# A Mamba layer and its feed-forward on one core: the split of the products by C between GpSimd and VectorE, ring depths, paired state copies, and the last 256 rows in two blocks

**Trace summary.** The page is one execution under the profiler, slowest core; times in us unless marked ns, Lnnn a source line. Parts: engine busy times, 40 slices in busy tenths (PEclk is TensorE's granted clock), DMA queues, the critical chain, the costliest instruction groups (busy, mean ns, idle before and its releaser), DMA issues. The chain is left out here.

```text
span 998.6 us, 14509 instructions
## 1 busy us (share of the span) xinstructions
PE 873.8 (88%) x4410; PEld 638.8 (64%) x4410; DVE 901.4 (90%) x1298; ACT 816.5 (82%) x1488; POOL 919.9 (92%) x447
## 2 busy tenths in 40 slices
PE   7398558997999989998999979999899977779896
PEld 3155445676766766676765867677766766657785
DVE  3589999999999999999999999999999999999940
ACT  3887768889689987899698997899798996689744
POOL 2599999999999999999999999999999999999910
PEclk9598779999999999999999999999999999799999
DMA  7345545455445544545444535455445553333200
GB/s 229 118 141 181 175 127 167 153 169 168 147 136 183 176 148 148 184 162 170 148 157 154 199 127 178 150 171 176 156 135 166 161 165 91 82 75 80 72 11 32
DMA packets 87580, 143.96 MB, mean 144 GB/s; under 512 B 11088, under 2 KB 24912, under 8 KB 87504
## 3 DMA queue, kind: packets, MB, share of 16 engines
q1 hardware_dynamic: 87232, 142.53, 44.6%
q10 hardware_dynamic: 272, 0.52, 0.1%
HBM read 138.30 MB, written 4.72 MB: 143 GB/s over the span
## 5 line engine op out<-in xcount | busy, mean ns | idle before, releaser
L452 POOL TENSOR_TENSOR dbu<-du,bbc 128x1024 f32<-128x1024 f32 x224 | 531.1, 2424 | 0.3
L555 ACT ACTIVATE dA<-delta,A 128x512 f32<-128x512 f32 x448 | 299.0, 684 | 73.6 <-DVE gd L780 62.7
L465 POOL TENSOR_TENSOR gg<-h,cbc 128x1024 f32<-128x1024 f32 x112 | 270.5, 2415 | 6.1 <-DVE h L752 3.5
L855 PE MATMUL y<-ident,gd 128*128 128x128 f32 x1152 | 172.2, 280 | 20.2 <-DVE gd L780 19.6
L752 DVE TENSOR_TENSOR_SCAN dA<-dA,dbu 128x512 f32<-128x512 f32 x144 | 170.1, 1214 | 6.2 <-POOL dbu L452 3.0
L855 PEld LDWEIGHTS y<-ident,gd 128*128 128x128 f32 x1152 | 138.9, 145 | 50.3 <-DVE gd L780 28.1
L780 DVE TENSOR_TENSOR gd<-dA,cbc 128x512 f32<-128x512 f32 x252 | 165.0, 677 | 0.0
L844 PE MATMUL pb<-x1T,w 128*128 128x256 f32 x416 | 109.1, 408 | 37.2 <-ACT hid L689 31.6
L752 DVE TENSOR_TENSOR_SCAN h<-dA,dbu 128x512 f32<-128x512 f32 x112 | 133.0, 1209 | 9.5 <-ACT dA L555 9.3
L752 DVE TENSOR_TENSOR_SCAN dA<-dA,state,dbu 128x512 f32<-128x512 f32 x108 | 134.0, 1273 | 4.4 <-ACT dA L555 2.5
L855 PE MATMUL y<-ident,gg 128*128 128x128 f32 x896 | 119.9, 278 | 1.1 <-POOL gg L465 1.1
(11 more groups left out here) (151 smaller groups left out, 1357.2 us busy)
## 6 DMA issues: line engine op xcount, KB each, us to landing
bbc<-bc_rows SPq DMA_DIRECT2D x224, 256.0 KB, 3.7
cbc<-bc_rows SPq DMA_DIRECT2D x224, 256.0 KB, 3.5
xT<-in_xT SPq DMA_DIRECT2D x8, 512.0 KB, 5.3
xz<-in_xT SPq DMA_DIRECT2D x8, 512.0 KB, 5.1
out<-y SPq DMA_DIRECT2D x16, 256.0 KB, 2.5
bbc<-bc_rows SPq DMA_DIRECT2D x32, 128.0 KB, 3.2
cbc<-bc_rows SPq DMA_DIRECT2D x32, 128.0 KB, 3.2
w<-in_w SPq DMA_DIRECT2D x2, 1024.0 KB, 8.5
```

The source lines that it names most:

```text
L452: nc.gpsimd.tensor_tensor(dbu[:, t % DB_RING, :].rearrange("p (a l) -> p a l", a=2), du[:, slot_of(s, 2 * half)], bbc[:, t % B_RING, :].un ...
L465: nc.gpsimd.tensor_tensor(gg[:, j % GG_RING, :].rearrange("p (a l) -> p a l", a=parts), h[:, j % H_RING, :].rearrange("p (a l) -> p a l", ...
L555: nc.scalar.activation(dA[:, i % DA_RING, :], delta[:, slot_of(s, k), b, :], ACT.Exp, scale=A[:, k, n:n + 1]).then_inc(s_da, 1)
L855: step = nc.tensor.matmul(y[:, at[0], at[1]:at[1] + P], src[:, a * width + tb * P:a * width + (tb + 1) * P], ident[:], start=fresh, stop=T ...
```

**Old kernel.**

| | before |
|---|---|
| median of 3 runs | 1000.89 us |
| the profiled execution: its own time | 1000.79 us |
| the profiled execution: span | 998.6 us |
| mean granted TensorE clock | 0.954 |
| POOL (GpSimd) busy | 919.9 us, 92% |
| DVE (VectorE) busy | 901.4 us, 90% |
| PE (TensorE) busy | 873.8 us, 88% |
| ACT (ScalarE) busy | 816.5 us, 82% |

**Reference program.**

```python
def mamba(x):                                   # [4, 1024, 256]
    xi, z = split(x @ in_proj_w.T)              # 512 + 512 channels
    u = silu(causal_conv4(xi) + conv_b)
    dt_low, B, C = split(u @ x_proj_w.T, [16, 32])
    delta = softplus(dt_low @ dt_proj_w.T + 2 * dt_proj_b)
    dA = exp(delta * A)                         # per channel and state, A = -exp(A_log)
    dBu = delta * B * u
    state = dA * state + dBu                    # along the tokens
    y = sum over the 16 states of state * C
    return ((y + u * D) * silu(z)) @ out_proj_w.T

x = layernorm(x + mamba(x))
x = layernorm(x + relu(x @ w1 + b1) @ w2 + b2)  # width 1024
```

**Change tried.**

- POOL_STATES: GpSimd multiplies by C for 6 states in the first half of each unit (it was 7) and for 7 in the second, and which states these are is changed; VectorE has the others.
- The ring of `dbu` is 4 deep (it was 3), that of `gd` 6 deep (it was 4).
- In even units but for the last one, VectorE copies the ends of the two blocks of a step in one instruction where the two lie in neighbouring banks of the ring of `dA`; ScalarE waits for that copy before it writes the first of the two banks again.
- The last 256 rows are taken as two blocks of 128 rows (`FIN_...`) through projection, norm, turn, both feed-forward layers, norm and store, each block with semaphores and PSUM banks of its own; before they were taken as one piece of 256.
- The first layer of the rows before them, those of the last unit but one (second piece), alternates between two PSUM banks.
- The tables of slots are changed throughout.

```diff
-DA_RING, DB_RING, H_RING, GD_RING, GG_RING, B_RING, C_RING = 3, 3, 2, 4, 2, 4, 4
-POOL_STATES = (0, 2, 4, 6, 8, 10, 12), (0, 2, 4, 6, 8, 10, 12)
+DA_RING, DB_RING, H_RING, GD_RING, GG_RING, B_RING, C_RING = 3, 4, 2, 6, 2, 4, 4
+POOL_STATES = (0, 2, 5, 7, 10, 12), (0, 2, 4, 6, 8, 10, 13)
-X_PE, X_ACT = (0, 0, 4, 10), (3, 4, 15, 16)
+X_PE, X_ACT = (0, 0, 5, 10), (4, 5, 15, 17)
-DT_PE, DT_ACT = (29, 33, 37, 41), (35, 36, 36, 38, 39, 39, 44, 44, 47, 48, 49, 49)
+DT_PE, DT_ACT = (29, 30, 39, 39), (35, 36, 37, 40, 40, 40, 44, 47, 48, 44, 47, 48)
-FIRST_X_PE, FIRST_X_ACT = (5, 5, 7, 8), (2, 2, 3, 5)
+FIRST_X_PE, FIRST_X_ACT = (13, 15, 15, 15), (12, 13, 15, 16)
-FIRST_DU_GP = (22, 48, 71, 94)
+FIRST_DU_GP = (25, 50, 69, 91)
-UD_ACT, OPEN_PE, EV_ACT = (-21, 8), 3, (38, 39)
-ACC_VE, ACC_POOL = 1, 4
+UD_ACT, OPEN_PE, EV_ACT = (-8, 0), 3, (38, 39)
+ACC_VE, ACC_POOL = 2, 4
-END_O_PE = ((6, 7), (9, 10), (40, 41), (84, 84))
+END_O_PE = ((8, 8), (10, 11), (40, 41))
...
+FIN_O_PE = (71, 75)
+FIN_E1_ACT = (73, 90)
...
+FIN_F1_PE = (97, 97, 104, 110)
+FIN_F2_PE = (119, 126)
...
+def due_final(s, q, tasks):
+    return [part for part, slot in enumerate(tasks) if QS * (s - LAST) + q == slot]
+
+def neighbours(t):
+    return t // SPU < LAST and 2 * t % DA_RING < DA_RING - 1
...
 KEPT = []
 for step in range(UNITS * SPU):
     of_pool, of_own = KEPT[-1] if KEPT else (0, 0)
-    KEPT.append((of_pool + (keeps_state(step) and on_pool(step)), of_own + 2 * (keeps_state(step) and not on_pool(step))))
+    copies = 1 if neighbours(step) else 2
+    KEPT.append((of_pool + (keeps_state(step) and on_pool(step)),
+                 of_own + copies * (keeps_state(step) and not on_pool(step))))
...
         def f1_bank(w, p, f):
-            if w == LAST:
-                return (pc[:], dA[:, 0, :], dA[:, 1, :], dA[:, 2, :])[f] if p else (pa[:], pc[:])[f % 2]
-            return turn_bank(w, p)
+            if w < LAST - 1:
+                return pb[:]
+            return ((pa[:], pc[:]) if w == LAST else (turn_bank(w, p), pa[:]))[f % 2]
...
+        def final_bank(stage, t):
+            return {"o": (dA[:, 2, :], y[:, 0, :]), "turn": (y[:, 1, :], dA[:, 0, :]),
+                    "f1": (pa[:], pc[:], dA[:, 1, :], dA[:, 2, :]), "f2": (pb[:], y[:, 1, :])}[stage][t]
...
+                    for t in due_final(s, q, FIN_OUT_SP):
+                        sp.wait_ge(s_fy2, t + 1)
+                        sp.dma_start(out_rows[LAST, 1, :, t, :], y2[:, 1, t, :]).then_inc(s_out[1], 16)
...
                                 act.wait_ge(s_cd, own_blocks(old) + 1)
+                                if keeps_state(old // 2) and old % 2 == 0 and neighbours(old // 2):
+                                    act.wait_ge(s_save, kept(old // 2)[1])
...
+                            elif neighbours(t):
+                                if b:
+                                    k, low = KT * n + 2 * half, (i - 1) % DA_RING
+                                    nc.vector.tensor_copy(state[:, k:k + 2].unsqueeze(2),
+                                                          dA[:, low:low + 2, L - 1:L]).then_inc(s_save, 1)
                             else:
...
+                    for t in due_final(s, q, FIN_R1_DVE):
+                        dve.wait_ge(s_fe1, t + 1)
+                        nc.vector.bn_stats(fstats[:, t, :], x1[:, 1, t, :]).then_inc(s_fst1, 1)
+                        dve.wait_ge(s_fst1, t + 1)
+                        nc.vector.bn_aggr(fmv[:, t, :], fstats[:, t, :]).then_inc(s_fvar1, 1)
...
+            def project(out, w, at, groups=range(KT)):
+                for c in groups:
+                    mm(out, zg[:, c, at:at + P], woT[:, c, :], c == 0, False)
+
+            def project_rest(out, w, at):
+                for a in range(MT):
+                    last = nc.tensor.matmul(out[:, a * P:(a + 1) * P], xz[:, w % 2, a, at:at + P], ident[:],
+                                            start=False, stop=a == MT - 1, is_transpose=True)
+                return last
...
+                    for t in due_final(s, q, FIN_O_PE):
+                        out, at = final_bank("o", t)[:, 0:DM], PW + t * P
+                        for b in range(2):
+                            pe.wait_ge(s_gate, 4 * LAST + 3 + b)
+                            project(out, LAST, at, (2 * b, 2 * b + 1))
+                        project_rest(out, LAST, at).then_inc(s_fo, 1)
...
+                    for part in due_final(s, q, FIN_F1_PE):
+                        t, g = divmod(part, 2)
+                        pe.wait_ge(s_fx1T, t + 1)
+                        pe.wait_ge(s_hid, WT * (2 * LAST + 1))
+                        for a in range(4):
+                            for c in range(MT):
+                                at = (4 * g + a) * P
+                                last = mm(final_bank("f1", part)[:, a * P:(a + 1) * P], w1[:, c, at:at + P],
+                                          x1T[:, c, t * P:(t + 1) * P], c == 0, c == MT - 1)
+                        last.then_inc(s_ff1, 1)
```

More of the change, by code:

```diff
@@ L70 @@
[L70 to L77, removed]
@@ new lines @@
+T_PE, T_ACT = (18, 41), ((28, 28, 30), (46, 46, 47))
+F1_PE, F1_ACT = ((25, 28, 29, 30), (43, 44, 50, 55)), ((31, 33, 35, 36), (49, 51, 54, 57))
+F2_PE, R2_DVE = ((33, 33, 33, 34), (57, 57, 58, 60)), ((52, 66), (84, 91))
+POW2_GP, N2_ACT, OUT_SP = (80, 99), ((92, 94, 99), (109, 116, 121)), (96, 123)
+E1_ACT, E2_ACT = (17, 25), (41, 69)
+M1_ACT, M2_ACT = (18, 30), (79, 96)
+END_O_PE = ((8, 8), (10, 11), (40, 41))
+END_E1_ACT = (14, 19, 49)
+END_R1_DVE = ((17, 18), (19, 25), (49, 52))
+END_M1_ACT = (20, 32, 61)
@@ new lines @@
+END_POW1_GP = (22, 34, 66)
+END_N1_ACT = ((21, 22, 23), (36, 38, 39), (66, 67, 69))
+END_T_PE = (15, 38, 63)
+END_T_ACT = ((24, 24, 26), (43, 44, 44), (69, 85, 87))
+END_F1_PE = ((22, 23, 29, 29), (40, 41, 44, 47), (65, 70, 73, 74))
+END_F1_ACT = ((29, 30, 32, 34), (47, 50, 54, 56), (73, 74, 76, 86))
+END_F2_PE = ((34, 34, 34, 34), (54, 58, 59, 59), (76, 88, 90, 96))
+END_E2_ACT = (40, 73, 100)
+END_R2_DVE = ((39, 47), (63, 87), (92, 106))
+END_M2_ACT = (55, 91, 104)
+END_POW2_GP = (73, 114, 117)
@@ new lines @@
+END_N2_ACT = ((72, 82, 87), (103, 114, 116), (118, 118, 123))
+END_OUT_SP = (65, 82, 93)
+FIN_O_PE = (71, 75)
+FIN_E1_ACT = (73, 90)
+FIN_R1_DVE = (79, 80)
+FIN_M1_ACT = (79, 96)
+FIN_POW1_GP = (85, 112)
+FIN_N1_ACT = (90, 97)
+FIN_T_PE = (96, 97)
+FIN_T_ACT = (98, 103)
+FIN_F1_PE = (97, 97, 104, 110)
+FIN_F1_ACT = (106, 108, 113, 115)
+FIN_F2_PE = (119, 126)
+FIN_E2_ACT = (120, 123)
+FIN_R2_DVE = (114, 115)
+FIN_M2_ACT = (123, 123)
+FIN_POW2_GP = (121, 122)
+FIN_N2_ACT = (123, 124)
+FIN_OUT_SP = (102, 107)
@@ L110, in due_rows @@
     for w in (s - 2, s - 1, s):
-        for p in range(2) if 0 <= w < UNITS else ():
+        for p in range(1 if w == LAST else 2) if 0 <= w < UNITS else ():
             if w < LAST - 1:
@@ L313, in build @@
         s_y2 = sem("s_y2")
+        s_fo = sem("s_fo")
+        s_fe1 = sem("s_fe1")
+        s_fst1 = sem("s_fst1")
+        s_fvar1 = sem("s_fvar1")
+        s_feps1 = sem("s_feps1")
+        s_frs1 = sem("s_frs1")
+        s_fnm1 = sem("s_fnm1")
+        s_fx1 = sem("s_fx1")
+        s_ftp = sem("s_ftp")
+        s_fx1T = sem("s_fx1T")
+        s_fx1b = sem("s_fx1b")
+        s_ff1 = sem("s_ff1")
+        s_fhid = sem("s_fhid")
+        s_ff2 = sem("s_ff2")
+        s_fe2 = sem("s_fe2")
+        s_fst2 = sem("s_fst2")
+        s_fvar2 = sem("s_fvar2")
+        s_feps2 = sem("s_feps2")
+        s_frs2 = sem("s_frs2")
+        s_fnm2 = sem("s_fnm2")
+        s_fy2 = sem("s_fy2")
         s_out = [sem(f"s_out{i}") for i in range(2)]
@@ L698, in _ @@
                             normalize(y2[:, p], nm2[:, p], rs2[:, p], s_y2, part - 1)
+                    for t in due_final(s, q, FIN_E1_ACT):
+                        act.wait_ge(s_fo, t + 1)
+                        act.wait_ge(s_tp, 2 * LAST)
+                        nc.scalar.activation(x1[:, 1, t, :], final_bank("o", t)[:, 0:DM], ACT.Copy).then_inc(s_fe1, 1)
+                    for t in due_final(s, q, FIN_E2_ACT):
+                        act.wait_ge(s_ff2, t + 1)
+                        act.wait_ge(s_out[1], 16 * LAST)
+                        nc.scalar.activation(y2[:, 1, t, :], final_bank("f2", t)[:, 0:DM], ACT.Copy).then_inc(s_fe2, 1)
@@ new lines, in _ @@
+                    for t in due_final(s, q, FIN_M1_ACT):
+                        act.wait_ge(s_fvar1, t + 1)
+                        at = t
+                        nc.scalar.activation(nm1[:, 1, t:t + 1], fmv[:, at, 0:1], ACT.Copy, scale=-1.0)
+                        nc.scalar.activation(rs1[:, 1, t:t + 1], fmv[:, at, 1:2], ACT.Identity,
+                                             bias=eps[:, 0:1]).then_inc(s_feps1, 1)
+                    for t in due_final(s, q, FIN_M2_ACT):
+                        act.wait_ge(s_fvar2, t + 1)
+                        at = 2 + t
```

(76 more changed lines are left out.)

63 lines of the change are left out of this document (29 added, 34 removed).

**Estimate beforehand.** The prediction took GpSimd to set the pace in the middle of the kernel, VectorE to bind the last unit and mostly TensorE the end. It summed 10 - 1 + 4 = 13 us, for 988 us, between 979 and 997.

**After the run.** About level: a run takes 0.19% less time than it did.

| | before | after |
|---|---|---|
| median of 13 runs each | 1001.75 us | 999.25 us |
| ratio to before, 95% interval | 1 | 0.9981 (0.9973 to 0.9990) |
| profiled execution, own time | 1000.79 us | 999.26 us |
| its span | 998.6 us | 997.3 us |

A forecast was written before the change was run, and what follows sets the result against it.

The forecast's parts named there:

- GpSimd busy 120.00 of 120 us: Middle of the kernel: GpSimd sets the pace with no idle time before its products, VectorE busy 115.87 of 120 us.
- GpSimd's work: Each of the eight units: one gg product less, 2.45 us of GpSimd, which then needs 118.9 us for a unit.
- VectorE's added products: Each unit: two more gd products of 0.677 us on VectorE, 1.35 us, giving about 117.9 us of work.
- a unit of GpSimd: One unit before: 32 dbu and 14 gg at 2.453 us, four du, four small powers, 121.4 us in all.
- the eleven copies that go: Every second unit: about eleven of VectorE's 36 single-column copies of 147 ns go, 1.6 us, 0.8 as mean over units.
- The step that failed: Units bound by GpSimd: period near 119.8 us, 1.6 us saved in each of about six and a half, 10 us.
- The last unit: Last of the eight units: bound by VectorE, given 1 us of loss.
- The end: Behind the last scan, some 43 us, mostly TensorE: blocks of 128 rows start the first norm earlier, saving 4 us.

**Why 13 us were forecast and 2 came.**

**Main cause: GpSimd was full, but it was not the only limit, and none of the others gave way.** (dbu is GpSimd's product with a row of B, which the scans on VectorE need beside ScalarE's exponentials; a unit is 512 tokens and has two halves of 16 steps.) The forecast read "GpSimd busy 120.00 of 120 us" as "what GpSimd saves, the kernel saves, less what VectorE adds". With one product of GpSimd cut to 16 of each 512 columns in the first half of the seven full units, 15 us of its work, and nothing added elsewhere, the kernel before took 1001.7 us, ratio 1.0001 (0.9989 to 1.0012). With two products of VectorE cut so in the same halves, 7 us of its work, and GpSimd left as it was, it took 1001.3 us. With both engines relieved, in both halves, it took 995.6 us: 5 to 6 us of the 14 that the smaller relief would have given if these two engines were the only limit. By the trace VectorE, busy for 57.9 of 59.2 us in the second half of each unit, set the pace there while dbu lay ready 1 to 6 us ahead; in the first half the two came in level. VectorE relieved in the second half alone was not tried. A row of the first trace told before any run how little a quicker dbu could give by itself: in the whole run VectorE waited 3.3 us for dbu, 9 times. That GpSimd was a limit all the same shows in the kernel before with Silu replaced by Relu, which takes table loads from ScalarE: there the waits for dbu rose to 11.3 us, and the seven full units fell by 1.1 us only.

The Trainium skill (Perfetto Trace Analysis, section "Identifying the Most-Contended Engine") says to find the engine with the highest occupancy and to optimize it first. Here that engine is GpSimd, and lightening it alone gave nothing: with the next engine at 97%, the measurement decides against that rule for this kernel.

**The saved time of GpSimd turned into waiting.** GpSimd's work fell as forecast, by one product of 2.32 us in each unit, and its idle time rose from 0.1 to 2.8 us in a unit; a unit takes 114.4 us where it took 114.2. Half of the new idle time stands in front of a row of B that has not landed (9.1 us in the run). VectorE's added products by themselves are not what ate it: with four of VectorE's products cut to 16 columns in each unit, the changed kernel took 998.8 us, against 999.25; VectorE's scans waited for exponentials the longer, 28.8 us in the run instead of 19.7.

**Part of the gain was held by ScalarE's late exponentials.** VectorE waits 8 us in 360 for ScalarE's exponentials, before and after. With Silu replaced by Relu, which takes some 12 of 14 table loads out of a unit, the changed kernel fell to 994.5 us and its seven full units by 6.4 us; the same edit took 1.1 us off those of the kernel before, where GpSimd left no room. By these single traces the split opened room of which about 5 us in those units could be used once ScalarE is out of the way. By the times of whole launches it is less: without those loads the change is worth 4 us (994.5 against 997.6 us, ratios to before 0.9926 and 0.9967) where it is worth 2 with them. With VectorE relieved as well the changed kernel took 992.9 us. For the rest of the missing 11 us the cause stays open. The traces show waits that the fixed orders of the engines make, among them a new one: ScalarE's exponentials wait for VectorE's paired state copies, 8.9 us in 360. Neither these copies nor the deeper rings nor the new tables were run alone, and TensorE, whose records leave 0.6 us of a 55.1 us first half, was not relieved in any run.

**Terms that were mis-sized.** The forecast took a unit of GpSimd for 121.4 us, by adding up the durations of records. Records of neighbours overlap: from start to start a product of 1024 columns is 2.32 us and not 2.45, a unit 114.2. It also took a copy of a state's end for 147 ns; from start to start it is 57 ns, so the eleven copies that go are worth 0.6 us in every second unit and not 1.6. Both errors are small beside the main cause. **The step that failed** is the one from GpSimd's work to the period of a unit: GpSimd was taken for the one limit, which gave a period "near 119.8", 1.6 us saved in each unit, 10 in all. Measured, the seven full units together became 1.4 us longer (799.7 and 801.1).

**The last unit** was forecast to lose 1 us and gained 1.6. The added product is there, VectorE's busy time in it rose by 1.0 us, from 110.6 to 111.6. What the forecast left out is that VectorE was also idle there for 2.5 of 113.1 us, waiting for exponentials; after the change it is busy for all of the 111.6 us. Which part of the change took these waits away was not tried. Eight first-layer matmuls (1.73 us) that moved from this unit to behind the last scan are no likely cause, as TensorE has over 23 us of idle time in the unit before and after.

**The end** was forecast to give 4 us and gave 1.5. The last 256 rows are taken as two blocks of 128. Part of the mechanism was right: two holes of TensorE (0.69 and 1.02 us) shrank to one of 0.25, and what follows the last matmul fell from 7.1 to 5.3 us. The miss is that TensorE works without a break there: an earlier first norm gives nothing while 35 us of matmuls stand in line, and 1.73 us more of them were put there. Last unit and end together, 3 us in the two traces, are all of the measured gain.

**The rings and the split belong together.** With the new split alone the kernel took 1014.4 us: VectorE stood 11.9 us in the seven full units for a place in the ring of its products with C (gd), 4 deep. With the split alone undone in the changed kernel it took 1020.5 us: exponentials came late, 21 us of waiting in 360. Neither is a price of the split; both say that the choice of states has to be taken together with the depth of the rings and the order of the other work.

**What to carry to other kernels.**

An engine at 100% of a stretch need not be the only limit: look up who waited for its results, and by how much those results come ahead of their use, half by half of the loop. Here two in-order engines were both above 96% and a third fed one of them through three banks; taking work off one of the two gave nothing, taking it off both gave less than half, and the rest became idle time. In such a loop expect a gain no larger than the direct waits for the engine, until a run with the next engine relieved too shows more. Add up an engine's work from start to start, not by the durations of its records, and check the sum against the measured period.

**What the runs showed that was not expected.**

- Records overlap: by 80 to 90 ns on VectorE, whether the record is 1271, 677 or 147 ns. On GpSimd the median record of the product with a row of B is 2420 ns before and 2369 ns after, while it takes 2.32 us from start to start in both. A GpSimd without idle time does not explain the longer records: in the kernel before with Silu replaced by Relu it is as full, and the record is 2359 ns. The cause stays open. The Trainium skill (Perfetto Trace Analysis, section "Optimizing Scalar/DVE Operations") says of ScalarE and VectorE that the write-acknowledgement part of an instruction overlaps with the next; these rows agree for VectorE.
- A copy of one column, recorded at 147 ns, moves what follows it by 57 ns; a copy of two columns from two banks by 63 ns.
- In five profiles of kernels with the same start (the kernel before, and it with an edit of the products alone) the first scan began 42.3 to 44.1 us after the span began, in five of the changed kernel and its edits 42.9 to 44.8. Differences of 1 or 2 us between single profiles are read within a stretch, not from the end.
